# Projection stage of a selective scan: GpSimd's two operations move to VectorE, two of VectorE's to ScalarE

## The diff under test

The bias of `dt` becomes a 109th row of the second projection's weights, and the copy from `px` to `xd` adds a column that is 1 in that row and 0 elsewhere. Both images are copied in one instruction. The first cast to bf16 moves from VectorE to ScalarE, which reads `px` once more. ScalarE forms -(1 + e) (`neg_w`) and takes the logarithm into a buffer of its own. VectorE forms the rounding rest, adds the maximum read from `pd`, adds the logarithm, which gives `dt`, and multiplies it by `u`. GpSimd has nothing left to do in the stage.

```diff
-XROWS = BROWS + RANK
+XROWS = BROWS + RANK + 1
...
             def x_proj(q):
+                if q:
+                    pe.wait_ge(high, q)
                 for b in range(IMAGES):
-                    if q:
-                        pe.wait_ge(xd_ready, q * 2 - 1 + b)
...
             def dt_proj(q):
-                pe.wait_ge(xd_ready, q * 2 + 2)
+                pe.wait_ge(xd_ready, q + 1)
                 if q:
-                    pe.wait_ge(positive, q)
+                    pe.wait_ge(maxed, q)
...
             def copy(q):
...
-                for b in range(IMAGES):
-                    act.wait_ge(projected, q * 2 + b + 1)
-                    nc.scalar.copy(xd[q % 2][:, b, :], px[b][0:XROWS, 0:G]).then_inc(xd_ready, 1)
+                act.wait_ge(projected, q + 1)
+                nc.scalar.activation(xd[q % 2][:, :, :], px[0:XROWS, :, 0:G], ACT.Identity, bias=one_row[0:XROWS, :]).then_inc(xd_ready, 1)
+                nc.scalar.copy(bc[:, :, cols(q)], px[0:BROWS, :, 0:G]).then_inc(high, 1)
 
             def softplus(q):
 
                 act.wait_ge(dt_done, q + 1)
                 if q:
-                    act.wait_ge(summed, q)
-                for ct in range(3):
-                    ins = nc.scalar.activation(e[:, ct, 0:G], pd[:, ct, 0:G], ACT.Abs, bias=dtb[:, ct:ct + 1])
-                ins.then_inc(abs_ready, 1)
+                    act.wait_ge(rounded, q)
+                nc.scalar.activation(e[:, :, 0:G], pd[:, :, 0:G], ACT.Abs).then_inc(abs_ready, 1)
                 act.wait_ge(abs_ready, q + 1)
                 nc.scalar.activation(e[:, :, 0:G], e[:, :, 0:G], ACT.Exp, scale=-1.0).then_inc(e_ready, 1)
-                for ct in range(3):
-                    ins = nc.scalar.activation(dt[:, ct, cols(q)], pd[:, ct, 0:G], ACT.Relu, bias=dtb[:, ct:ct + 1])
-                ins.then_inc(positive, 1)
-                act.wait_ge(corrected, q + 1)
-                nc.scalar.activation(e[:, :, 0:G], one_e[:, :, :], ACT.Ln).then_inc(ln_ready, 1)
+                act.wait_ge(e_ready, q + 1)
+                if q:
+                    act.wait_ge(ln_ready, q)
+                nc.scalar.activation(neg_w[:, :, :], e[:, :, 0:G], ACT.Identity, bias=minus_one[:, :], scale=-1.0).then_inc(w_ready, 1)
+                act.wait_ge(w_ready, q + 1)
+                if q:
+                    act.wait_ge(dt_ready, q)
+                nc.scalar.activation(ln_w[:, :, :], neg_w[:, :, :], ACT.Ln, scale=-1.0).then_inc(ln_ready, 1)
...
             def parts(q):
...
-                dve.wait_ge(xd_ready, q * 2 + 2)
-                chain(nc.vector.tensor_copy(bc[:, :, cols(q)], x[0:BROWS, :, :]))
+                dve.wait_ge(high, q + 1)
                 chain(nc.vector.tensor_tensor(rest[:, :, :], x[0:64, :, :], bc[0:64, :, cols(q)], ALU.subtract))
                 chain(nc.vector.tensor_copy(bc[0:64, :, cols(q)], rest[:, :, :]))
...
             def log1p(q):
 
-                dve.wait_ge(e_ready, q + 1)
-                nc.vector.tensor_scalar(one_e[:, :, :], e[:, :, 0:G], 1.0, None, ALU.add).then_inc(one_ready, 1)
-                dve.wait_ge(one_ready, q + 1)
-                if q >= 2:
-                    dve.wait_ge(dt_added, q - 1)
-                nc.vector.scalar_tensor_tensor(out=corr[q % 2][:, :, :], in0=one_e[:, :, :], scalar=1.0, in1=e[:, :, 0:G],
-                                               op0=ALU.subtract, op1=ALU.subtract).then_inc(corrected, 1)
-                dve.wait_ge(corrected, q + 1)
+                dve.wait_ge(w_ready, q + 1)
+                if q:
+                    dve.wait_ge(dt_ready, q)
+                nc.vector.scalar_tensor_tensor(out=more[:, :, :], in0=neg_w[:, :, :], scalar=1.0, in1=e[:, :, 0:G],
+                                               op0=ALU.add, op1=ALU.add).then_inc(rounded, 1)
+                dve.wait_ge(rounded, q + 1)
+                nc.vector.scalar_tensor_tensor(out=more[:, :, :], in0=pd[:, :, 0:G], scalar=0.0, in1=more[:, :, :],
+                                               op0=ALU.max, op1=ALU.add).then_inc(maxed, 1)
+                dve.wait_ge(maxed, q + 1)
                 dve.wait_ge(ln_ready, q + 1)
-                nc.vector.scalar_tensor_tensor(out=corr[q % 2][:, :, :], in0=e[:, :, 0:G], scalar=ln_one[:, 1:2], in1=corr[q % 2][:, :, :],
-                                               op0=ALU.subtract, op1=ALU.subtract).then_inc(summed, 1)
+                nc.vector.scalar_tensor_tensor(out=dt[:, :, cols(q)], in0=ln_w[:, :, :], scalar=ln_one[:, 1:2], in1=more[:, :, :],
+                                               op0=ALU.subtract, op1=ALU.add).then_inc(dt_ready, 1)
+                dve.wait_ge(dt_ready, q + 1)
+                nc.vector.tensor_tensor(du[:, :, cols(q)], dt[:, :, cols(q)], u[:, :, cols(q)], ALU.mult)
 
             ahead(parts, log1p)
-
-        @block.gpsimd
-        def _(pool):
-            for q in range(GI):
-                pool.wait_ge(positive, q + 1)
-                pool.wait_ge(summed, q + 1)
-                nc.gpsimd.tensor_tensor(dt[:, :, cols(q)], corr[q % 2][:, :, :], dt[:, :, cols(q)], ALU.add).then_inc(dt_added, 1)
-                pool.wait_ge(dt_added, q + 1)
-                nc.gpsimd.tensor_tensor(du[:, :, cols(q)], dt[:, :, cols(q)], u[:, :, cols(q)], ALU.mult)
```

More of the change, by code:

```diff
@@ L316, in _ @@
                 sp.dma_start(sel[1][:, :], c["ident"]).then_inc(loaded, 16)
-            for tile, src in ((ds[:, :], w["ds"]), (proj[0][:, :, :], w["x_proj"]), (proj[1][:, :, :], w["dt_proj"]), (proj[2][:, :], w["dt_b"])):
+                sp.dma_start(proj[2][:, :], c["one_row"]).then_inc(loaded, 16)
+            for tile, src in ((ds[:, :], w["ds"]), (proj[0][:, :, :], w["x_proj"]), (proj[1][:, :, :], w["dt_proj"])):
                 sp.dma_start(tile, src[k]).then_inc(proj_in, 16)
-            sp.wait_ge(proj_in, 64)
+            sp.wait_ge(proj_in, 48)
             if empty is not None:
@@ L395, in _ @@
                 nc.vector.tensor_tensor(wl[:, :, :, :], win[:, :, :, :], wh[:, :, :, :], ALU.subtract).then_inc(w_split, 1)
-                dve.wait_ge(loaded, 80)
+                dve.wait_ge(loaded, 96)
             dve.wait_ge(a_exp, 1)
@@ L412, in _ @@
             if before == 0:
-                act.wait_ge(loaded, 80)
+                act.wait_ge(loaded, 96)
             nc.scalar.activation(alog[:, :, :], alog[:, :, :], ACT.Exp).then_inc(a_exp, 1)
@@ L461, in _ @@
             silu(TURNS - 1, 1)
-            act.wait_ge(proj_in, 64)
+            act.wait_ge(proj_in, 48)
             for ct in range(TURNS):
@@ L467, in ss2d_project @@
 def ss2d_project(nc, k, proj, u, dt, du, bc, cd):
-    wx, wd, dtb = proj
+    wx, wd, one_row = proj
     with Stage(nc, f"b{k}") as s:
@@ L473, in ss2d_project @@
         rest = s.sb("rest", [64, IMAGES, G])
[L474 to L477, removed]
+        minus_one, ln_one = s.sb("minus_one", [P, 1]), s.sb("ln_one", [P, 2])
+        neg_w, ln_w, more = (s.sb(x, [P, 3, G]) for x in ("neg_w", "ln_w", "more"))
+        px = s.ps("px", [P, IMAGES, BANK])
         pd, e = s.ps("pd", [P, 3, BANK]), s.ps("e", [P, 3, BANK])
         c_out = [s.sem(f"c_out{v}") for v in range(2)]
-        (projected, xd_ready, cut, split, dt_done, abs_ready, e_ready, one_ready, corrected, ln_ready, summed, positive, dt_added, u_ready,
-         one_set) = (s.sem(x) for x in ("projected xd_ready cut split dt_done abs_ready e_ready one_ready corrected ln_ready summed "
-                                        "positive dt_added u_ready one_set").split())
+        (projected, xd_ready, high, split, cut, dt_done, abs_ready, e_ready, w_ready, rounded, ln_ready, maxed, dt_ready, one_set, ln_one_set) = (
+            s.sem(x) for x in ("projected xd_ready high split cut dt_done abs_ready e_ready w_ready rounded ln_ready maxed dt_ready one_set "
+                               "ln_one_set").split())
         block = s.block()
@@ L498, in _ @@
             for q in range(GI):
-                sp.wait_ge(xd_ready, q * 2 + 2)
+                sp.wait_ge(xd_ready, q + 1)
                 sp.dma_start(cd.rearrange("b n l -> n b l")[:, :, cols(q)], xd[q % 2][NS:BC, :, :]).then_inc(c_out[q % 2], 16)
@@ L507, in x_proj @@
             def x_proj(q):
+                if q:
+                    pe.wait_ge(high, q)
                 for b in range(IMAGES):
-                    if q:
-                        pe.wait_ge(xd_ready, q * 2 - 1 + b)
-                    nc.tensor.matmul(px[b][0:XROWS, 0:G], wx[:, 0, :], u[:, b, cols(q)], start=True, stop=False)
-                    nc.tensor.matmul(px[b][0:XROWS, 0:G], wx[:, 1 + b, :], u[:, 2, cols(q)],
-                                     start=False, stop=True).then_inc(projected, 1)
+                    nc.tensor.matmul(px[0:XROWS, b, 0:G], wx[:, 0, :], u[:, b, cols(q)], start=True, stop=False)
+                    ins = nc.tensor.matmul(px[0:XROWS, b, 0:G], wx[:, 1 + b, :], u[:, 2, cols(q)], start=False, stop=True)
+                ins.then_inc(projected, 1)
             def dt_proj(q):
```

(39 more changed lines are left out.)

## What the kernel has to compute

```python
x_dbl = jnp.einsum('bkdl,kcd->bkcl', xs, x_proj_weight)       # 192 channels -> 12 + 16 + 16 rows
dts, Bs, Cs = jnp.split(x_dbl, [R, R + N], axis=2)
dts = jnp.einsum('bkrl,kdr->bkdl', dts, dt_projs_weight) + dt_projs_bias[None, :, :, None]
dts = jax.nn.softplus(dts)
...
h = h * jnp.exp(dt_t[..., None] * A) + (dt_t * u_t)[..., None] * B_t[:, :, None, :]
y_t = jnp.einsum('bkdn,bkn->bkd', h, C_t)
```

## The kernel as it stood

| | |
|---|---|
| median of 3 runs | 5039.79 us (5034.6 to 5046.25) |
| profiled execution | 5034.22 us |
| span of its trace | 5031.4 us |
| PE busy | 4006.5 us (80%) |
| DVE busy | 3423.3 us (68%) |
| ACT busy | 1874.1 us (37%) |
| POOL busy | 2043.8 us (41%) |

### One profiled run, no edit

The page is one execution under the profiler, slowest core; times in us unless marked ns, Lnnn a source line. Parts: engine busy times, 40 slices in busy tenths (PEclk is TensorE's granted clock), DMA queues, the critical chain, the costliest instruction groups (busy, mean ns, idle before and its releaser), DMA issues. The chain is left out here.

```text
span 5031.4 us, 51782 instructions
## 1 busy us (share of the span) xinstructions
PE 4006.5 (80%) x17598; PEld 2183.0 (43%) x17598; DVE 3423.3 (68%) x3696; ACT 1874.1 (37%) x2761; POOL 2043.8 (41%) x1173
## 2 busy tenths in 40 slices
PE   5577766787577757768986999999968968889968
PEld 3233333333233323325553666666644535555522
DVE  6799878997899779973552323232354977777756
ACT  4444353445444544432332222222245742222235
POOL 4377646774577547752552000000064643333300
PEclk9799988999899979999887999999989988998879
DMA  4045524553255214554655545454364221221221
GB/s 148 19 157 163 158 75 133 161 163 112 89 166 164 71 46 154 163 171 130 224 188 217 175 164 175 164 175 164 127 223 148 77 103 48 67 66 57 67 73 66
DMA packets 283722, 655.65 MB, mean 130 GB/s; under 512 B 33619, under 2 KB 162051, under 8 KB 279875
## 3 DMA queue, kind: packets, MB, share of 16 engines
q1 hardware_dynamic: 262514, 573.73, 35.1%
q0 software_dynamic: 16128, 66.07, 3.7%
q10 hardware_dynamic: 4944, 14.22, 0.7%
HBM read 500.34 MB, written 153.58 MB: 130 GB/s over the span
## 5 line engine op out<-in xcount | busy, mean ns | idle before, releaser
L781 POOL TENSOR_TENSOR c_hc<-c_h,c_cb 128x768 f32<-128x768 f32 x576 | 1042.7, 1811 | 448.4 <-DVE c_h L762 434.3
L689 PE MATMUL c_py<-c_hc,ss2d_ident 128*128 128x512 f32 (+1 forms) x2304 | 893.1, 510 | 315.0 <-POOL c_hc L781 314.5
L689 PEld LDWEIGHTS c_py<-c_hc,ss2d_ident 128*128 128x128 f32 x2304 | 395.2, 190 | 793.7 <-POOL c_hc L781 508.3
L762 DVE TENSOR_TENSOR_SCAN c_h<-c_a,c_carry,c_pb 128x768 f32<-128x768 f32 x384 | 691.4, 1801 | 0.0
L709 ACT ACTIVATE c_a<-ss2d_dt,ss2d_aneg 128x768 f32<-128x768 f32 x576 | 537.0, 933 | 315.5 <-DVE c_h L762 284.4
L754 DVE TENSOR_TENSOR c_pb<-c_pb,ss2d_du 128x768 f32<-128x768 f32 x576 | 542.0, 942 | 37.7 <-PE c_pb L675 36.8
L1320 PE MATMUL m_ph<-m_xt,m_wt 128*128 128x384 f16 x2916 | 493.1, 327 | 1.9 <-DMA m_wt<-wsp 1.6
L1606 POOL DMA_INDIRECT g_ye<-yd,l_yat x72 | 77.9, 1082 | 1023.2 <-DVEq L1522 1003.0
L1334 PE MATMUL m_py<-m_wt,m_hh 128*128 128x384 f16 x1944 | 478.3, 326 | 0.0
L1368 ACT ACTIVATE m_act_out<-m_ph,m_b 128x384 f32<-128x384 f32 x324 | 170.2, 577 | 713.0 <-PE m_ph L1320 713.0
L1320 PEld LDWEIGHTS m_ph<-m_xt,m_wt 128*128 128x128 f16 x2916 | 282.2, 98 | 182.5 <-issue 4.1
(11 more groups left out here) (322 smaller groups left out, 7006.0 us busy)
## 6 DMA issues: line engine op xcount, KB each, us to landing
c_cb<-cd SPq DMA_DIRECT2D x384, 384.0 KB, 3.5
m_wt<-wsp SPq DMA_DIRECT2D x54, 2304.0 KB, 8.7
c_cb<-cd SPq DMA_DIRECT2D x384, 192.0 KB, 3.4
xs<-a_zero SPq DMA_DIRECT2D x51, 576.0 KB, 7.3
o_wc<-in_wm POOLq DMA_DIRECT2D x24, 768.0 KB, 8.1
wsp<-o_ws POOLq DMA_DIRECT2D x24, 768.0 KB, 5.1
xbc<-v_out SPq DMA_DIRECT2D x14, 1152.0 KB, 4.6
m_xg<-xs SPq DMA_DIRECT2D x27, 576.0 KB, 8.1
```

The source lines that it names most:

```text
L689: ins = nc.tensor.matmul(py[:, top:end], ident[:, :], hc[m % ABUFS][:, top:end], start=False, stop=n == NS - 1)
L762: nc.vector.tensor_tensor_scan(h[m % HBUFS][:, :], a[m % ABUFS][:, :], pb[m % BBUFS][:, 0:SEG], carry[:, n:n + 1] if seg else 0.0, ALU.mul ...
L781: nc.gpsimd.tensor_tensor(hc[m % ABUFS][:, :], h[m % HBUFS][:, :], cb[m % HBUFS][:, :], ALU.mult).then_inc(weighed, 1)
```

## Measured

New time over old: 0.996, so close to no change.

The changed kernel takes 5020.73 us (median of 9 runs, 5012.71 to 5030.64), the kernel before 5039.79 us. The ratio is 0.996, with a 95% interval of 0.9949 to 0.9971: about 20 us faster (15 to 26), where 34 us were forecast.

A forecast was written before the change was run, and what follows sets the result against it. VectorE bounds the old projection rounds, the `pd` loop the new: five rounds 54.5 instead of 60.1 us, tail 9.2 instead of 13.6, start 2 later; 8 us a direction, 32 to 34 in all; 5006 us, between 4978 and 5022.

The forecast's parts named there:

- the stretching comes from GpSimd: VectorE in the projection stage: without GpSimd's pair beside it the stretching should end, about 4.6 us in a contended round.
- limits the new rounds: Projection rounds: a longer loop, second wide sum freeing `pd`, then TensorE, ScalarE and VectorE, sets the round; 10.9 us expected.
- The start: Start of the projection stage: about 2 us later, as both images are copied and cast before the next projection.
- The tail: End of each direction's projection stage, after the last absolute value: about 9.2 us instead of 13.6 us.
- The half clock: TensorE's matmuls in the loop: idling nearly 4 us a round puts most at half rate, so 10.9 us a round.
- At full clock throughout: TensorE's four matmuls in the loop at 2.82 us: rounds of 9.3 us, a gain of some 63 us.
- The way to slower that was named: Both projections at half clock in the loop: about 16.5 us a round, 5120 us; held unlikely, slower overall 0.02.

## Afterwards

### Why the direction was right and the gain smaller than forecast

The main cause of the outcome: taking GpSimd out of the stage ended VectorE's waiting for GpSimd's operations (the median of the subtraction fell from 3.25 to 0.94 us). But the mean round, from one absolute value to the next, only fell from 12.01 to 11.37 us. The change put TensorE's four matmuls of the second projection, which fill the single buffer `pd`, into a chain that every round has to pass through. They ran there at a granted clock of 0.50 to 0.68 and took 4.90 us on average, against 2.82 us at full clock. The projection stage runs four times, once for each direction, with six rounds in it. The four stages gained 23.6 us: 17.6 us in the tails (from the last absolute value to the last product) and 12.8 us in the rounds, less 6.9 us for the later start (up to the first absolute value).

- **That the stretching comes from GpSimd** was right, though the row that the forecast cited shows only the spread of the times and not their cause. With GpSimd's two operations moved to VectorE and nothing else, no subtraction took longer than 0.95 us, and the kernel took 5007.0 us. With the product put back on GpSimd in the changed kernel, the cast behind the subtraction went from 0.55 to 2.85 us again.
- **That the buffer of the second projection, `pd`, limits the new rounds**, and not VectorE's 8 us of work, was right. With two such buffers the steady round fell to 8.24 us, VectorE was nearly without gaps, and the kernel took 4946.9 us; moving to SBUF only the tile `e`, which made room for the second buffer, left 5020.3 us.
- **The start** was forecast 2 us later and came 1.7 us later (10.2 to 12.0 us). **The tail** was forecast at 9.2 us and is 9.14 us, against 13.54 us before.
- **The half clock was in the forecast, but too small.** This is the term that was mis-sized. The round was put at 10.9 us, which is 4.4 us for the four matmuls, most of them at half rate, and 6.5 us for the rest of the chain. The rest was right, 6.47 or 6.48 us in every one of the 20 rounds. The matmuls took 4.90 us on average, from 4.02 to 5.46 us, and in 8 rounds all four ran at half clock. The round was 0.47 us longer than forecast for it, 9.4 us in all.
- **What is left.** The terms of the forecast add up to 32 us, and its time stands for 34 us. From 32 us the longer matmuls take 9.4 us and the earlier start gives back 1, which leaves the 23.6 us measured in the stages. The medians differ by 4.5 us less than that. This lies outside the stage and is not explained: the time outside the four stages ran from 4692.8 us (the kernel before) to 4710.8 us over the eleven traces, with 4702.1 us in the changed kernel, and one trace of a kernel is too few to tell a cause from this spread.

The measured 5020.7 us lies 1.3 us inside the upper end of the range, 5022 us, and single executions took from 5012.7 to 5030.6 us. The mechanism was right; that the time fell just inside the range is in part luck.

At full clock throughout 63 us were forecast as the gain, with rounds of 9.3 us. With additional matmuls that kept TensorE busy while it waited, four of five rounds took 9.33 us. The kernel took 4990.8 us, 49 us below the kernel before, as the fifth round of each direction was slow again.

The way to slower that was named, both projections in the chain at half clock, did not happen: the first projection ran while ScalarE worked on the round.

The forecast did not draw one consequence of its own reading: if the waiting for GpSimd is the cause, moving the two operations alone should be enough. It is, and it beats the whole change (5007.0 against 5020.7 us). In that kernel the buffer comes free early, as ScalarE takes the maximum in the middle of the round, and TensorE's clock does not matter: the four matmuls took from 2.82 to 5.46 us, and the steady rounds were 11.22 us all the same. What the rest of the change does is to shorten VectorE's chain, which pays only when the buffer is doubled: doubled in the kernel with only GpSimd's operations moved, the steady round is still 10.66 us; in the changed kernel 8.24 us.

### What to carry to other kernels

When an operation's median is several times its shortest time, look for the engine that runs beside it in the long cases, and move that work alone first. When work is taken from the limiting engine, look for the chain through the single buffers that is left, and add up its links at the clock that the idle engine will really have; doubling the buffer was worth 74 us here, more than the change itself. Work moved to another engine must also stand where its input is ready. With two buffers, one of VectorE's casts was moved to ScalarE: placed between the absolute value and the exponential it cost 43 us, placed behind the logarithm it gained about 9 us.

### What the runs showed of the hardware that was not expected

A GpSimd operation can be the one that waits: with the product put back on GpSimd in the changed kernel, it took 3.26 us when it started 0.16 us behind a VectorE subtraction; the shortest product of the kernel before took 2.61 us. Its median there was 3.21 us.

The clock's fall is not tied to the idle time in a simple way. In the kernel before, it stood at 0.50 from 184.00 us, 2.4 us after a burst of matmuls had ended. In the changed kernel TensorE idled from 182.20 to 185.80 at 1.00, began its four matmuls at 1.00, and fell to half clock in the middle of them:

```profile
182.20:185.80 3.60, 0.00 (x0) 0.00 (x0) 2.72 (x3) 3.41 (x4) 0.00 (x0) 1.00 0.01 1
```

```profile
185.90:186.40 0.50, 0.50 (x2) 0.37 (x3) 0.50 (x1) 0.00 (x0) 0.00 (x0) 1.00 0.38 68
186.50:189.50 3.00, 3.00 (x6) 1.47 (x6) 2.93 (x4) 0.00 (x0) 0.00 (x0) 0.50 0.00 0
```

So matmuls after an idle stretch can begin fast and turn slow, and rounds of 10.5 to 11.9 us stand side by side in one kernel, with matmuls of 4.02 to 5.46 us. The Trainium skill, in TensorE: Matmul & The Clock Gate, section "HAM oscillation — how this bites in real kernels", describes a loop in which every burst of matmuls starts at half clock after the wait before it; the eight rounds with all four matmuls at 0.50 agree, this one begins at 1.00.

1 + e took 1.34 us with its input in PSUM and 0.74 us with input and output in SBUF, the same 128 x 1152 elements.
